# Masked cross attention: the query projection moved to the end of TensorE's step, its evacuation to the head of the next step on ScalarE and VectorE

## What was changed

On TensorE `project_q(j)` runs last in its even step instead of first. On ScalarE and VectorE the evacuation of the query projection runs first in its odd step instead of after the exponentials and the reciprocal. No instruction is added or dropped and no lag, buffer or wait condition is changed.

```diff
@@ tensor
                 for s in range(FIRST, END):
-                    j = at_pair(s, AT_Q)
-                    if j is not None:
-                        project_q(j)
                     if 0 <= s < UNITS:
                         scores(s)
                     if 0 <= s - AT_TURN < UNITS:
@@
                     j = at_pair(s, AT_PROJECT)
                     if j is not None:
                         project_out(j)
+                    j = at_pair(s, AT_Q)
+                    if j is not None:
+                        project_q(j)
@@ scalar
                 for s in range(FIRST, END):
+                    j = at_pair(s, AT_Q_OUT)
+                    if j is not None:
+                        act.wait_ge(s_q_ps, j + 1)
+                        act.activation(of_pair(j)[0], ps[:, QS, :], ACT.Copy).then_inc(s_q, 1)
                     if 0 <= s < UNITS:
                         act.wait_ge(s_nmax, s + 1)
@@
-                    j = at_pair(s, AT_Q_OUT)
-                    if j is not None:
-                        act.wait_ge(s_q_ps, j + 1)
-                        act.activation(of_pair(j)[0], ps[:, QS, :], ACT.Copy).then_inc(s_q, 1)
@@ vector
                 for s in range(FIRST, END + 1):
+                    j = at_pair(s, AT_Q_OUT)
+                    if j is not None:
+                        dve.wait_ge(s_q, j + 1)
+                        hi, lo = of_pair(j)
+                        dve.tensor_tensor(lo, ps[:, QS, :], hi.bitcast(F32), ALU.subtract).then_inc(s_q_rest, 1)
                     if 0 <= s < UNITS:
                         dve.wait_ge(s_score, s + 1)
@@
-                    j = at_pair(s, AT_Q_OUT)
-                    if j is not None:
-                        dve.wait_ge(s_q, j + 1)
-                        hi, lo = of_pair(j)
-                        dve.tensor_tensor(lo, ps[:, QS, :], hi.bitcast(F32), ALU.subtract).then_inc(s_q_rest, 1)
```

## The computation

```python
q = (text_hidden @ Wq).reshape(B, T_text, N_HEADS, HEAD_DIM).transpose(0, 2, 1, 3)
k = (vision_tokens @ Wk).reshape(B, T_vis, N_KV_HEADS, HEAD_DIM).transpose(0, 2, 1, 3)
v = (vision_tokens @ Wv).reshape(B, T_vis, N_KV_HEADS, HEAD_DIM).transpose(0, 2, 1, 3)
k = jnp.repeat(k, GROUPS, axis=1)
v = jnp.repeat(v, GROUPS, axis=1)
scores = jnp.einsum('bhtd,bhsd->bhts', q, k) / scale
scores = jnp.where(mask, scores, -jnp.inf)
attn = jax.nn.softmax(scores, axis=-1)
out = jnp.einsum('bhts,bhsd->bhtd', attn, v)
out = out.transpose(0, 2, 1, 3).reshape(B, T_text, N_HEADS * HEAD_DIM)
return out @ Wo
```

## The kernel as it stood

| | before |
|---|---|
| median of 3 runs | 1492.95 us |
| profiled execution, its own time | 1497.19 us |
| its span | 1495.3 us |
| PE / PEld busy | 88% / 68% |
| DVE / ACT / POOL busy | 49% / 42% / 35% |
| mean granted TensorE clock | 0.95 |

### One profiled run, no edit

The page is one execution under the profiler, slowest core; times in us unless marked ns, Lnnn a source line. Parts: engine busy times, 40 slices in busy tenths (PEclk is TensorE's granted clock), DMA queues, the critical chain, the costliest instruction groups (busy, mean ns, idle before and its releaser), DMA issues. The chain is left out here.

```text
span 1495.3 us, 22110 instructions
## 1 busy us (share of the span) xinstructions
PE 1311.2 (88%) x7508; PEld 1015.4 (68%) x7508; DVE 727.5 (49%) x1670; ACT 634.8 (42%) x1615; POOL 530.4 (35%) x498
## 2 busy tenths in 40 slices
PE   4689986998998999968999999768888887999997
PEld 3556653564665665657888888567777776878885
DVE  4366644653735725654333333734444444833335
ACT  2656642542624624423434442434444443434332
POOL 1310003433524524424555554022222221445544
PEclk8889997999999999979999999889999999999999
DMA  6011101000000000051111110000000000244332
GB/s 215 1 41 34 32 10 43 1 1 0 0 0 0 0 0 0 0 162 43 46 59 42 42 42 1 19 0 1 1 1 1 1 1 33 64 127 122 101 95 85
DMA packets 43299, 54.85 MB, mean 37 GB/s; under 512 B 6592, under 2 KB 36032, under 8 KB 42976
## 3 DMA queue, kind: packets, MB, share of 16 engines
q1 hardware_dynamic: 43232, 53.97, 11.9%
HBM read 48.58 MB, written 1.18 MB: 33 GB/s over the span
## 5 line engine op out<-in xcount | busy, mean ns | idle before, releaser
L115 PE MATMUL ps<-c_hT,c_w_parts 128*128 128x512 f32 x768 | 181.0, 392 | 0.6 <-DVEq L1234 0.6
L115 PEld LDWEIGHTS ps<-c_hT,c_w_parts 128*128 128x128 f32 x768 | 143.0, 189 | 29.0 <-issue 0.7
L1641 POOL TENSOR_TENSOR d_prob<-d_prob,d_inv 128x512 f32<-128x512 f32 x64 | 66.6, 1041 | 239.1 <-DVE d_inv L1603 239.0
L1035 POOL TENSOR_TENSOR b_prob<-b_prob,b_inv 128x256 f32<-128x256 f32 (+1 forms) x128 | 104.8, 828 | 101.8 <-DVE b_inv L956 101.8
L115 PE MATMUL ps<-e_hT,e_up 128*128 128x512 f32 x576 | 140.0, 396 | 0.1
L1006 ACT ACTIVATE b_prob<-ps,b_nmax 128x128 f32<-128x128 f32 (+1 forms) x256 | 105.6, 421 | 74.1 <-DVE b_nmax L951 74.1
L1290 POOL TENSOR_TENSOR c_act<-c_hidden,c_act 128x512 fp32r<-128x512 f32 x64 | 81.6, 1297 | 130.1 <-ACT c_act L1191 130.1
L1527 ACT ACTIVATE d_prob<-ps,d_nmax 128x256 f32<-128x256 f32 x128 | 59.6, 470 | 157.1 <-DVE d_nmax L1599 157.1
L115 PEld LDWEIGHTS ps<-e_hT,e_up 128*128 128x128 f32 x576 | 109.1, 190 | 24.9 <-DVE e_hidden L1880 0.5
L882 PE MATMUL ps<-b_kz,b_qT 128*128 128x256 f32 (+1 forms) x256 | 116.9, 542 | 2.9 <-ACT b_qT L996 2.9
L684 DVE TENSOR_REDUCE a_nmax<-ps 128x2 fp32r<-128x512 f32 x128 | 81.8, 686 | 59.0 <-PE ps L570 58.6
(11 more groups left out here) (313 smaller groups left out, 2829.0 us busy)
## 6 DMA issues: line engine op xcount, KB each, us to landing
c_w<-in_L_ffn_w SPq DMA_DIRECT2D x48, 256.0 KB, 3.1
e_raw<-in_e_blocks SPq DMA_DIRECT2D x24, 384.0 KB, 3.3
e_spread<-e_weights SPq DMA_DIRECT2D x16, 384.0 KB, 4.3
a_kz<-a_kT SPq DMA_DIRECT2D x128, 32.0 KB, 1.8
e_spread<-e_weights SPq DMA_DIRECT2D x16, 256.0 KB, 4.3
wq<-in_L_ffn_wq SPq DMA_DIRECT2D x1, 2048.0 KB, 11.7
wo<-in_L_ffn_wo SPq DMA_DIRECT2D x1, 2048.0 KB, 16.8
wq<-in_L_xattn_Wq SPq DMA_DIRECT2D x1, 2048.0 KB, 10.9
```

Of the source, the lines that this page charges most:

```text
L115: mm = pe.matmul(out, lhsT[a], rhs[b], start=start and n == 0, stop=stop and n == len(terms) - 1)
L1035: pool.tensor_tensor(p, p, inv[:, u, :].unsqueeze(2).to_broadcast([P, 2, keys]), ALU.mult).then_inc(s_prob, 1)
L1641: pool.tensor_tensor(p, p, inv[:, u, :].unsqueeze(2).to_broadcast([P, GQ, SEQ]), ALU.mult).then_inc(s_prob, 1)
```

## A guess before measuring

A loop between the engines, 8.81 us a pair, was taken to bound the attention steps, with a new one of 8.13 us replacing it. 30 pairs of 0.68 give 20 us, or about 15; expected 1474.5 us, between 1466 and 1484.

## Timing with the edit

Change in run time: -2.6%.

The changed kernel takes 1453.80 us (median of 4 runs, 1449.79 to 1462.67) against 1492.76 us before on the same chip: ratio 0.974, 95% interval 0.969 to 0.979. It is 39 us faster. The forecast was 18.5 us, so the direction was right and the size about half of what was measured.

The account below looks back on a forecast made before the run.

Parts of the forecast that it names:

- The wait that goes: TensorE's stop at the query projection for VectorE's low part of the one before, 47.8 us in 29 waits, should vanish.
- the loop that comes: Attention pairs: values, projection, query copy, low part, odd maximum, exponentials, probabilities' copy, two low parts, back to TensorE: about 8.13 us.
- The terms as written: Attention pair: values 1.5, projection 1.7, then 0.62, 0.60, 1.63, 0.62, 0.60 and 0.84 us, given as about 8.13 us.
- The rival: Odd maximum waits behind whole query evacuation; handoffs 0.1 us dearer each give 9.0 us, about 1499 us; no separate chance.
- The turns of a batch: VectorE's extra operations at a batch's turn fit in the new 8.13 us loop; if not hidden, gain about 15 us.
- VectorE's extra operations: VectorE's work at a batch's turn, said to stand in the old loop and fit in the new; no separate size.
- 30 pairs of 0.68 give 20 us: Attention stage: 30 pairs each save 0.68 us, old loop 8.81 against new 8.13 us, together 20 us.
- values and projection stand ahead of the query copy: Attention pairs: values (1.5 us) and projection (1.7 us) precede the query copy, itself ahead of the odd maximum, making a new loop.

## Looking back

### Why the prediction was half right

**The wait that goes, and the loop that comes: right.** The forecast said that TensorE's wait for the queries' low part would vanish and that a new loop through values, projection, query copy, its low part, the odd maximum, exponentials and two more low parts would bind the kernel at about 8.13 us a pair. The wait (47.8 us in 29 times) is gone but for 1.9 us in the first pairs, and the loop is there link by link, at 8.02 us. The terms as written add up to 8.11 and not to 8.13; the two of TensorE were shorter than forecast (values 1.46 for 1.5, projection 1.63 for 1.7), and the others came within 0.01 us each. The rival, each handoff 0.1 us dearer and the kernel at 1499 us, did not come about.

**The turns of a batch: hidden as forecast, for two reasons and not one.** They were said to be hidden in the new loop. Before, three steps at each turn were 3.1 us longer in sum; after, they are plain, since VectorE has idle time there: it stands idle for 1.00 us ahead of the query's low part in a plain pair and for 0.33 us where it does a batch's extra work. Two of the three long steps held VectorE's own extra work (0.86 and 0.73 us over a plain 8.55). The third was 1.49 us over it, and its matmuls ran at the lower clock: the granted clock was 0.79 to 0.80 in the 8 us around each such step before, and 1.00 from 1000 to 1200 us after. So the forecast's reason, VectorE's extra operations, covers 1.6 of the 3.1 us; the return of the clock at the turns was not in it.

**The step that failed: "30 pairs of 0.68 give 20 us".** The sum took the mean of the whole stage, 8.81 us a pair, as the old cost, and the steady loop of 8.13 us as the new cost, for opening pairs too. From the first to the last query low part the mean fell from 8.81 to 7.37 us (273.1 and 228.3 us over 31 steps), 1.44 us a pair and not 0.68. The steady part alone, from the first to the last low part of the values, gave 22.7 us. That this is close to the 20 forecast is in part luck: it is 25 steps of 0.91 us, and the last six steps gave nothing, where the forecast had 30 of 0.68. The opening, from the first low part of the queries to the first low part of the values, fell from 49.7 to 29.9 us. These 19.8 us, 3.3 us a step over six steps, were in no term of the sum.

**The main cause of what was missed** is that opening: the first pairs, in which values and output projections don't stand yet. The 39 us are two near halves, one from the steady pairs, one from the opening. Run with the old order for pairs 0 to 6 and the new one for the rest, the kernel took 1476.0 us, against 1458.8 us for the full change and 1494.0 us for the kernel before, on the same chip. That is 18.1 us for the new order in the steady pairs and 17.2 us more for having it in the opening too. The two numbers are less exact than they look: in the profiles the openings differ by 20.2 us (50.1 and 29.9), and the work behind the attention stage took 239.0 us in the mixed kernel against 235.3 in the full change. The traces' own split is 22.7 us for the steady part and 19.8 us for the opening.

In the opening the old order is a chain with nothing to overlap it: projection, both scores, maximum, exponentials, copy, low part, and only then the next projection, 6.62 us at the upper clock. In the new order the low part is made ahead of the odd maximum and exponentials, and a pair takes 3.78 us. While TensorE waits in the old order its clock falls: the granted clock was 0.53 in the first 10 us of the opening, and a projection took 2.93 us instead of 1.69. With matmuls of zeros put into these waits of the old kernel, and nothing else changed, the time fell from 1493.0 to 1487.2 us and the opening from 49.7 to 42.8 us. So the clock has about 6 to 7 us of the opening's 20, and perhaps more. The order itself has at least 9: the first four steps, at a clock of 1.00 in both, took 23.0 us in the old order with the zeros and 13.8 us in the new one. The 4 us that are left are not divided, since the clock fell to 0.83 in the later steps with the zeros. The Trainium skill, "TensorE: Matmul & The Clock Gate", section "HAM oscillation", tells of a kernel in which TensorE waits for a transfer in every turn of its loop and starts each burst of matmuls at the lower clock, so that a repeated wait costs more than its own length. This trace agrees in part, with waits for a semaphore in the place of transfers: two projections behind waits of 1.41 us and one behind 3.05 us took 2.93 us, while another behind 3.05 us took 1.69 us.

**Which half of the change does it.** The forecast treated the change as one. With TensorE's half alone the kernel took 1471.3 us, with the half on ScalarE and VectorE alone 1446.1 us and again 1446.3 us, and with both 1453.8 and 1458.8 us. Either half takes the old wait away in the steady pairs, and the evacuation's is the stronger one. In the opening each half alone leaves part of it: 6.7 us in 5 waits with TensorE's half, 11.1 us in 7 waits with the other, and 1.9 us in 2 waits with both, against 18.4 us in 7 waits up to 1008 us in the kernel before. On top of the evacuation's half, moving the projection makes a steady pair 1.0 us longer (8.02 against 7.02), since the query copy then waits 1.10 us for a projection that has just begun; it pays back 9.4 us in the opening (29.9 against 39.3, and against 41.9 in a second profile) and hides the turns of a batch, which took 1.7 us more than plain steps. The forecast had seen this price, as "values and projection stand ahead of the query copy", and did not ask what each half would do without the other.

What stays open: how the 22.7 us of the steady part divide between clock and order (the steps put 13 us on the plain pairs, 25 of 0.53, and the rest on the turns and the last opening pairs); and what each half would bring in the opening with the clock held at 1.00. Neither was run.

### What to carry to other kernels

Cost the filling of a software pipeline by itself. Its first turns lack the parts that hide a wait, so an ordering change can be worth several times more there than in a steady turn (here 3.3 us a step against 0.9), and a mean over the whole stage hides this. When a change moves a producer and its consumer together, draw the loop for each move alone: here the consumer's move alone was worth more than both moves together (1446 us against 1454 and 1459).

### What the runs showed that was not expected

- A matmul burst that computes nothing made a kernel faster: 42 matmuls of zeros in TensorE's waits, 1493.0 to 1487.2 us (ratio 0.994 to 0.998), since the granted clock stayed at 1.00 over the first 30 us of the stage.
- The same length of wait does not set the clock alone. A projection behind a wait of 1.41 us ran at the lower clock before (959.51 us, 2.93 us long) and at the upper one after:

```profile
960.12 1.69 PE L115 MATMUL ps<-d_hT,d_to_q 128*128 128x256 f32 x12 [1.41 <-DVE d_q_or_o_rest L1601]
```

  Two profiles of one kernel, the evacuation moved alone, differ in the same way: the projection behind its first wait of 1.41 us took 1.69 us in one and 2.93 us in the other, and the openings are 39.3 and 41.9 us. So a difference of 2 to 3 us between single openings says little.

- The kernel with the evacuation alone starts the next stage at a lower clock. Its first two full stretches there, against one of the changed kernel at the same place:

```profile
1218.00:1228.00 10.00, 9.95 (x48) 9.95 (x48) 4.85 (x12) 4.04 (x8) 3.86 (x4) 0.50 0.14 39
1228.00:1238.00 10.00, 10.00 (x33) 8.03 (x34) 6.31 (x35) 3.72 (x6) 1.99 (x2) 0.70 0.13 39
```

```profile
1228.00:1238.00 10.00, 9.72 (x54) 9.17 (x55) 7.04 (x17) 4.34 (x9) 3.89 (x4) 0.67 0.14 38
1238.00:1248.00 10.00, 10.00 (x44) 8.16 (x43) 7.72 (x40) 4.84 (x9) 2.88 (x3) 0.96 0.26 80
```

  The rest of its span is 3.9 us longer than the changed kernel's (238.7 against 234.8 us), and 3.1 us in its second profile. Reaching that stage sooner is not what decides it: the kernel with the old order for pairs 0 to 6 reaches it 16 us later than the full change beside it (1237.0 against 1221.0 us), has a granted clock of 0.50 in 1247 to 1257 us as well, and takes 239.0 us for the rest. Why the clock comes back later was not tested.
